# Four reorderings in the first slots of a fused cross-attention and ternary feed-forward kernel

### What does this kernel compute?

```
# attention on the layer-normed x
q_big  = einsum((ln(x) @ Wq.T), w_kc_q)          # 16 heads, 192 wide
kv     = kv_c * cos + rotate_half(kv_c) * sin
scores = (q_big @ W_qr) @ (kv @ W_kr)^T          # 64 x 64 a head
ctx    = softmax(scores) @ kv                    # 64 wide a head
x      = x + (ctx @ w_kc_kv^T) @ Wo.T
# feed-forward with ternary weights and 8-bit activations
wq = clip(round(w * s), -1, 1) / s,  s = 1 / mean(|w|)
xq = clip(round(xn * t), -128, 127) / t,  t = 127 / max(|xn|),  xn = rmsnorm
h  = gelu(xq(ln(x)) @ w1q.T);  out = x + xq(h) @ w2q.T
```

### Which lines change?

Four lists are reordered in the first slots; no operation is added or taken out.

- SP: in a slot, the write and the spread of the reciprocals (`rinv_rows`, `rinv_spread`) are issued ahead of the load of w2, the load of x and the swap of the context, and so is the `turn_g` that stood between.
- POOL: `norm_x` for the next tiles comes ahead of `ctx_lo` in slots 2, 6 and 8 (in slot 4 it already did).
- ACT: in slots 4 and 6 the exponentials come ahead of the second copy of the queries and of the second half of `ctx_hi`.
- PE: in slot 0 the product that totals the absolute weights (`w_total`) comes ahead of eight idle products.

```diff
--- before.py
+++ after.py
@@ -415,6 +415,11 @@
                         shift_rows(n)
                     if n % 2 and tile(n - 10):
                         turn_g(n - 10)
+                    if n % 2 and tile(n - 9):
+                        turn_g(n - 9)
+                    if tile(n - 1):
+                        rinv_rows(n - 1)
+                        rinv_spread(n - 1)
                     if n == 0:
                         sp.dma_start(w2_s[:, :, :], w2_t.rearrange("(a p) n -> p a n", p=P)).then_inc(sem["w2_loaded"], 16)
                     if 1 <= n < 7:
@@ -422,11 +427,6 @@
                     if n in (3, 4, 5):
                         sp.wait_ge(sem["rope_done"], n - 2)
                         swap_kv(n - 2)
-                    if n % 2 and tile(n - 9):
-                        turn_g(n - 9)
-                    if tile(n - 1):
-                        rinv_rows(n - 1)
-                        rinv_spread(n - 1)
                     if tile(n - 11):
                         store(n - 11)
                 store(20)
@@ -597,6 +597,9 @@
                         norms((n - 6) // 2)
                     if n % 2 and tile(n - 9):
                         g_round(n - 9)
+                    if n in (2, 6, 8):
+                        norm_x(pool, n + 4)
+                        norm_x(pool, n + 5)
                     if n == 4:
                         reciprocal_deviations(pool, 2)
                         norm_x(pool, 8)
@@ -608,7 +611,7 @@
                         centre(n - 3)
                     if n % 2 and 7 <= n < 16:
                         reciprocal_deviations(pool, n // 2)
-                    if n % 2 == 0 and n != 4 and tile(n + 4):
+                    if n % 2 == 0 and n not in (2, 4, 6, 8) and tile(n + 4):
                         norm_x(pool, n + 4)
                         norm_x(pool, n + 5)
                     if n % 2 == 0 and tile(n - 9):
@@ -800,12 +803,17 @@
                         square_g(n - 8)
                     if tile(n - 2):
                         ctx_hi(n - 2, 0)
+                    if tile(n - 2) and n not in (4, 6):
                         ctx_hi(n - 2, 1)
-                    if k < NB:
+                    if k < NB and n not in (4, 6):
                         q_out(k, b + 1)
                     if tile(n):
                         exp(n, 0)
                         exp(n, 1)
+                    if n in (4, 6):
+                        q_out(k, b + 1)
+                    if n in (4, 6):
+                        ctx_hi(n - 2, 1)
                     if n % 2 == 0 and tile(n - 8):
                         square_g(n - 8)
                     if turns(n):
@@ -1152,10 +1160,10 @@
                         queries(k, b + 1)
                     if n % 2 and tile(n - 7):
                         up(n - 7, 0)
+                    if n in (0, 2):
+                        w_total(n // 2)
                     if n == 0:
                         idle(CB[0], 8)
-                    if n in (0, 2):
-                        w_total(n // 2)
                     if tile(n):
                         shifts(n)
                     if n == 0:
```

### What did one profiled run look like?

One profiled execution on the slowest core, in us unless ns is written; L12 is line 12 of the kernel. 1 busy time (PEld: TensorE's weight loads), 2 busy tenths in 40 slices (PEclk: granted clock), 3 DMA queues, 4 the chain that ended last, 5 costly groups with the idle time before them and its releaser, 6 DMA issues.

```text
span 398.9 us, 9040 instructions
## 1 busy us (share of the span) xinstructions
PE 378.0 (95%) x2938; PEld 288.9 (72%) x2954; DVE 313.5 (79%) x664; ACT 266.8 (67%) x487; POOL 270.3 (68%) x410
## 2 busy tenths in 40 slices
PE   7999998999999999999999999999999999898896
PEld 6778656677767777778777878787878877575675
DVE  0444968778899898988788888888888889897874
ACT  1246365444577868686868786868688786869693
POOL 2127717756476787878886776868686867685984
PEclk9999999999999999999999999999999999999999
DMA  7994354445303243433425252524434253435443
GB/s 212 366 352 203 110 154 130 139 135 121 109 16 86 65 108 82 110 94 89 112 71 134 69 135 68 126 76 103 102 81 113 67 132 70 129 95 130 116 107 106
DMA packets 62862, 48.11 MB, mean 121 GB/s; under 512 B 47712, under 2 KB 53216, under 8 KB 62432
## 3 DMA queue, kind: packets, MB, share of 16 engines
q1 hardware_dynamic: 62208, 44.00, 41.1%
q10 hardware_dynamic: 608, 3.54, 2.4%
HBM read 31.92 MB, written 4.46 MB: 91 GB/s over the span
## 4 chain that ended last, share of the span: by engine, by line
PE 41%; POOL 25%; issue 15%; DVE 7%; DMA 6%; SPq 4%; ACT 1%; POOLq 1%; DVEq 0%
POOL cl L470 6%; PE ps L889 4%; PE ps L891 4%; PE ps L890 4%; PE ps L945 4%; PE hps L955 3%; PE hps L957 3%; PE hps L956 3%; POOL tq L496 3%; PE ps L1014 3%; PE hps L1024 3%; PE hps L908 3%; POOL qb L500 3%; DMA wk_a<-wk_t 2%; POOL yc L481 2%
## 5 line engine op out<-in xcount | busy, mean ns | idle before, releaser
L470 POOL TENSOR_TENSOR cl<-cr,ch 128x512 fp32r<-128x512 f32 x60 | 76.3, 1293 | 72.5 <-ACT ch L667 72.5
L651 ACT ACTIVATE qf<-ps 128x512 f32<-128x512 f32 x64 | 38.2, 597 | 70.2 <-PE ps L891 70.2
L889 PE MATMUL ps<-xh,ah 128*128 128x256 f32 x256 | 75.7, 296 | 0.5 <-DVE al L1381 0.2
L890 PE MATMUL ps<-xl,ah 128*128 128x256 f32 x256 | 72.0, 281 | 0.0
L891 PE MATMUL ps<-xh,al 128*128 128x256 f32 x256 | 71.9, 281 | 0.0
L955 PE MATMUL hps<-bh,ch 128*128 128x256 f32 x224 | 66.5, 297 | 0.0
L957 PE MATMUL hps<-bh,cl 128*128 128x256 f32 x224 | 63.1, 282 | 0.0
L956 PE MATMUL hps<-bl,ch 128*128 128x256 f32 x224 | 63.0, 281 | 0.0
L889 PEld LDWEIGHTS ps<-xh,ah 128*128 128x128 f32 x256 | 48.2, 188 | 17.5 <-issue 15.7
L667 ACT ACTIVATE ch<-cr 128x512 fp32r<-128x512 f32 x64 | 39.2, 631 | 21.5 <-DVE cr L1268 21.3
L1268 DVE TENSOR_TENSOR cr<-ps,rb 128x512 f32<-128x512 f32 x64 | 41.3, 685 | 11.0 <-issue 6.8
(11 more groups left out here) (157 smaller groups left out, 872.7 us busy)
## 6 DMA issues: line engine op xcount, KB each, us to landing
rb<-rinv_d SPq DMA_DIRECT2D x64, 256.0 KB, 3.9
xs<-x SPq DMA_DIRECT2D x8, 512.0 KB, 4.2
out<-xs SPq DMA_DIRECT2D x32, 128.0 KB, 3.6
wq_s<-wq SPq DMA_DIRECT2D x2, 1024.0 KB, 14.3
w_s<-w_t SPq DMA_DIRECT2D x2, 1024.0 KB, 6.7
wo_s<-wo_t ACTq DMA_DIRECT2D x1, 2048.0 KB, 10.7
wk_a<-wk_t SPq DMA_DIRECT2D x2, 512.0 KB, 7.5
kvs<-kvn SPq DMA_DIRECT2D x8, 128.0 KB, 3.9
```

Source lines behind the costliest of these rows:

```text
L470: pool.tensor_tensor(cl[:, u % 2, :, b * S:(b + 1) * S], cr[:, :, b * S:(b + 1) * S], ch[:, u % 2, :, b * S:(b + 1) * S].bitcast(F32), ALU ...
L889: pe.matmul(o, ah[:, c, cols], xh[:, k % 2, c, :], start=(c == 0), stop=False)
L890: pe.matmul(o, ah[:, c, cols], xl[:, k % 2, c, :], start=False, stop=False)
```

### How long did it take before?

| | before |
|---|---|
| three runs, us | 401.11, 400.14, 401.81; median 401.11 |
| the profiled execution, us | 400.75, span 398.9 |
| PE busy | 378.0 us, 95% of the span |
| DVE, ACT, POOL busy | 313.5, 266.8, 270.3 us |
| PE busy, 0 to 20 and 20 to 40 us | 17.02 and 19.13 of 20 us |
| PE busy, 40 to 50, 50 to 60, 60 to 70 us | 9.08, 9.18, 8.99 of 10 us |
| PE busy, 70 to 80, 80 to 90, 90 to 100 us | 9.15, 9.73, 9.55 of 10 us |
| PE busy, 130 to 200 and 200 to 300 us | 69.07 of 70 and 99.45 of 100 us |
| granted clock of TensorE | 1.0 in every stretch |

### What did the forecast say?

TensorE was taken to bound the kernel, with only its early idle time to be won. The terms 0.9 + 0.8 + 0.7 = 2.4 us took 401.1 to 398.7 us, range 396.8 to 400.6.

### Did it help?

The edit saved 1.1% of the run time.

Over 16 runs each, the changed kernel takes 396.7 us and the kernel before 400.66 us at the median; the ratio is 0.9888, 95% interval 0.9866 to 0.9911. The change makes the kernel 1.1% faster: about 4.5 us by the ratio (0.0112 x 400.66), 4.0 us by the medians, which are over all runs where the ratio leaves out the slow ones (a run of 400.8 us at a granted clock of 0.987, for one). The profiled execution took 396.86 us, with a span of 394.9 us and a granted clock of 1.00.

A forecast was written before the change was run, and what follows sets the result against it.

The forecast's parts named there:

- Direction and carrier: Whole kernel: TensorE bounds it, so early slots starting sooner carry through to the end; faster by over 0.5%, chance 0.58.
- Slot 0, the weight's total ahead of idle products: Slots 0 and 1: with the total first, VectorE is about 1.8 us ahead and TensorE's 0.92 us wait goes; 0.9 us.
- Slots 1 and 2, the loads behind the spread: Reciprocals' chain to the first division: sooner write and slot 1's sooner maxima win about 0.8 us of a 1.03 us wait.
- Slots 4 and 6, the exponentials ahead of a query copy: ScalarE's exponentials no longer stand behind a 0.58 us query copy; 0.7 us for both slots.
- GpSimd's part, x normalised ahead of a subtraction: POOL idles 10.76 us before its first subtraction, so normalising x ahead of it is free.
- The forecast's way to the slower side: Late x load holds VectorE's maxima; delayed context copies hold POOL and projection; about 403.2 us; slower by over 0.5%, chance 0.07.

### Why was the prediction right on the direction and wrong on the size?

**The main cause: the reciprocals' write to DRAM no longer waits behind a load of 512 KB.** SyncE's reordering alone, on the kernel before, made it 2.5 us faster (ratio 0.9938, 0.9899 to 0.9976), and with that reordering taken out of the changed kernel only 2.1 of the 4.5 us were left (ratio 0.9948, 0.9914 to 0.9981). SyncE issues the write of a tile's reciprocals, stands still until it has landed, and then issues the spread that brings them back; the division, the copy of the context and the exponentials follow. The 4 KB write landed a median of 3.0 us after its issue in the kernel before and 1.7 us after it in the changed one. The first division started at 54.58 us instead of 57.30; counted from the start of its slot it came 1.79 us sooner, 0.45 by the write's sooner issue and 1.43 by the spread that could follow the write sooner, less 0.09 behind them.

- Direction and carrier: a gain was forecast, because TensorE is busy for 99.45 of the 100 us from 200 to 300 us and so time won early is kept. That held. The scores of slot 9 start 4.99 us sooner and those of slot 31 4.79 us sooner. The forecast of 398.7 us was 2.0 us above the measured 396.7, outside its range of 396.8 to 400.6 by 0.1 us. Of these 2.0 us 0.4 are its starting value (401.1 from three runs, 400.66 over sixteen) and 1.6 the gain: 2.4 us forecast, 4.0 us measured between the medians and 4.5 us by the ratio. The forecast also held that only TensorE's idle time can be won. Most of it was that: of the 5.22 us that slots 0 to 8 lost, idle time gave 4.37 (5.81 before, 1.44 after), but busy time gave 0.85 (79.96 and 79.11 us for the same 607 records of matmuls), which the forecast did not count.
- Slot 0, the weight's total ahead of idle products, 0.9 us forecast: right. The slot after it went from 8.78 to 7.64 us, in each of the six profiled kernels with this order. With this part alone the time fell by a ratio of 0.9978 (0.9938 to 1.0018), which is 0.9 us but not resolved from none. So the step is shown in the slot, and its size in the time is not.
- Slots 1 and 2, the loads behind the spread, 0.8 us forecast: **this is the step that failed**. It counted the load's 0.42 us of issue and part of a 1.03 us wait of the scores for the exponentials. Three things were missing. First, a small DMA issued behind a large one on SyncE's queue was charged its own landing only; here that landing went from 3.0 to 1.7 us, more than the issue. Second, slot 2 held two waits of TensorE on the same chain, 0.59 us of the contexts for the division and 1.03 us of the scores for the exponentials, 1.62 us in all, and both were in the trace; slot 2 lost 1.78 us, and 1.77 with SyncE's list alone reordered. Third, the same order recurs in every slot up to 6, and the forecast took one slot of it: with SyncE's list alone reordered slot 4 lost 0.27 us and slot 6 lost 0.66. In slot 5 two loads of the context stood ahead of the write as well, so that it was issued 2.07 us after the reciprocals were ready, and is now issued 0.40 us after them. Measured in time, the term is 2.5 us (by the interval 1.0 to 4.0) and not 0.8.
- That the write has to be ahead of the loads, and the spread need not be, was shown by putting the loads between the two: the write then landed in 1.4 us, the spread took 4.7 us instead of 3.9, and the kernel kept a ratio of 0.986 (0.9797 to 0.9922, four runs), with slots 0 to 8 only 0.40 us longer than in the changed kernel. With the write behind the loads as well, slots 0 to 8 took another 2.83 us.
- The Trainium skill, "DMA: Bandwidth & Descriptors", section "Queues, rings and completion order", says that each DMA engine takes the descriptors of one issuer's ring in order and that a transfer's semaphore increment lands only after every earlier write of that engine. The trace agrees: in slot 1 of the kernel before, the load was issued at 48.43 us and landed 3.7 us later, at 52.13, and the write issued behind it landed at 52.41 us (its DMA ran from 49.60 for 2.81 us), after which SyncE issued the spread at 52.43.
- Slots 4 and 6, the exponentials ahead of a query copy, 0.7 us forecast: open. Slot 4 lost 0.55 us in all, and 0.27 with SyncE's list alone reordered. Slots 4 and 6 together are 0.33 us longer with SyncE's list alone reordered than in the changed kernel (8.90 + 8.92 and 8.62 + 8.87), which would make the term too large; with ScalarE's list put back in the changed kernel they were 0.26 and 1.09 us longer, the latter with a wait for the DMA of the row maxima. In time that was 0.5 us, a ratio of 0.99 (0.9862 to 0.9938), not told from the changed kernel's. With SyncE's list put back, slot 4 kept its 0.55 us, and slot 5 gave them back by being 0.79 us longer, as its division waited until the spread landed at 84.0 us.
- GpSimd's part, x normalised ahead of a subtraction, which the forecast took to cost nothing: no run speaks against that, and it is not what wins slot 2 (7.68 us with GpSimd's list put back). But it is needed beside ScalarE's new order, as without it TensorE waited 1.0 us for the normalised x in slot 7. In slot 6 ScalarE's new order copies the second half of the context behind the exponentials, GpSimd's subtraction comes after that copy, and x normalised behind the subtraction is late. The time itself, a ratio of 0.9901 (0.9866 to 0.9936), does not resolve it.
- The forecast's way to the slower side, about 403.2 us, a price with no sum behind it, by a load of x some 5 us later: in slot 1 it went out at 50.99 us instead of 48.43, 2.6 us later and not 5, the loads took 6.0 us instead of 4.0 to land, and no engine's wait from 34 to 115 us is put down to them. The delayed half copies did hold GpSimd up, in slot 6 for 2.30 us in the changed kernel and for 3.46 us with GpSimd's list put back, but TensorE waited for it, 1.0 us, only in the latter.
- What stays open: slots 6 to 8. They are 1.76 us shorter after than before, but they were also 1.01 us shorter with SyncE's list put back and 1.11 us shorter with the weight's total alone moved (in an execution with a granted clock of 0.70 in its first 34 us), and slot 6 was 1.09 and 1.25 us longer than after with ScalarE's or GpSimd's list put back, each time with a wait for the DMA of the row maxima (0.8 and 1.0 us). The row maxima's DMA stands in SyncE's list behind two transposing DMAs of 2.6 us: with ScalarE's list put back it was issued 1.65 us after the maxima were ready, so it also depends on how soon SyncE is through with the slot ahead. One execution each does not part the orders from the chance of the landings. Nor do the single profiles resolve the tail, where 0.8 us of the 4.8 us are missing (394.9 - 398.9 is 4.0). SyncE's part and the weight's total alone come to 2.5 and 0.9 us of the 4.5; how the rest divides between ScalarE's and GpSimd's orders and chance is open, as each put back alone moved the time by 0.5 us, within the intervals.

### What carries over to other kernels?

Before a small transfer on whose landing an engine's list stands still, look at what that queue has issued just ahead of it: the cost is the issues of the earlier transfers and, on top, the later landing of the small one. Put latency-bound transfers first and bulk loads with slack behind them; here the bulk load took 2.0 us longer and nobody waited. To size such a move, add up every wait of the bottleneck engine that hangs on the chain, in every slot where the pattern recurs, and reckon that a change made elsewhere in the slot can be given back in the next one (0.55 us of slot 4 came back as 0.79 us in slot 5) as long as the chain is not shortened.

### What did the runs show of the hardware that was not expected?

The landing of a 4 KB write to DRAM depended on its place in SyncE's queue: a median of 3.0 and 3.1 us behind a 512 KB load, 1.7, 1.5 and 1.4 us ahead of it (with the change, with SyncE's list alone reordered, and with the loads between write and spread). Behind such a load a 256 KB spread, issued about 1 us later, landed in 4.7 us instead of 3.9: in that place the spread suffers by a fifth, where the small write nearly doubles. A wait of TensorE that went away took slightly more than its own length with it: 1.14 us for a wait of 0.92 in slot 1, and 1.78 us for waits of 1.62 in slot 2. The same 57 records of matmuls took 0.24 us less busy time in slot 1 (7.81 and 7.57) and 0.16 less in slot 2 (7.84 and 7.68); the profile does not say why.
